# A vision tower on one core: attention rounds written out, and the last sixteen keys on column and row tiles

**Profiler page.** The page is one execution under the profiler, slowest core; times in us unless marked ns, Lnnn a source line. Parts: engine busy times, 40 slices in busy tenths (PEclk is TensorE's granted clock), DMA queues, the critical chain, the costliest instruction groups (busy, mean ns, idle before and its releaser), DMA issues. The chain is left out here.

```text
span 1074.6 us, 25726 instructions
## 1 busy us (share of the span) xinstructions
PE 978.8 (91%) x6544; PEld 852.9 (79%) x6545; DVE 677.2 (63%) x2717; ACT 655.7 (61%) x2261; POOL 650.9 (61%) x662
## 2 busy tenths in 40 slices
PE   6999879999999999999978975899898998989997
PEld 4787658888888888888876951789897988978987
DVE  2555556666666666666653548667676666766766
ACT  1333458888887878888873341456564555746665
POOL 1444446666666666666664416757576665766666
PEclk9999979999999999999995875899999999999999
DMA  8776043333333333333303000233232332323332
GB/s 329 244 247 234 29 149 103 102 99 99 99 105 108 106 105 115 105 102 100 101 1 125 2 1 20 93 118 122 92 119 94 114 119 90 118 91 117 119 121 89
DMA packets 37236, 119.43 MB, mean 111 GB/s; under 512 B 4090, under 2 KB 15610, under 8 KB 32762
## 3 DMA queue, kind: packets, MB, share of 16 engines
q1 hardware_dynamic: 35096, 113.05, 31.5%
q10 hardware_dynamic: 2018, 5.13, 1.2%
HBM read 112.56 MB, written 5.60 MB: 110 GB/s over the span
## 5 line engine op out<-in xcount | busy, mean ns | idle before, releaser
L1267 POOL TENSOR_TENSOR hidden_lo<-hidden,hidden_hi 128x384 fp32r<-128x384 f32 x216 | 240.1, 1112 | 129.1 <-ACT hidden_hi L1379 127.2
L757 ACT ACTIVATE probs<-probs,neg_max 128x144 f32<-128x144 f32 x576 | 230.5, 402 | 16.4 <-DVE neg_max L859 14.6
L1437 DVE TENSOR_TENSOR silu<-silu,gates 128x384 f32<-128x384 f32 x192 | 122.8, 639 | 98.4 <-ACT silu L1365 43.3
L1379 ACT ACTIVATE hidden_hi<-hidden 128x384 fp32r<-128x384 f32 x216 | 113.3, 524 | 74.0 <-DVE hidden L1408 66.7
L1365 ACT ACTIVATE silu<-g_ps 128x384 f32<-128x384 f32 x216 | 105.5, 488 | 85.0 <-PE g_ps L1307 83.6
L859 DVE CUSTOM_DVE_ANT_0 probs<-attn_ps,bias 128x144 f32<-128x144 f32 x512 | 130.9, 302 | 33.5 <-issue 33.4
L657 PEld LDWEIGHTS attn_ps<-k_sb,y 128*128 128x128 f32 x1024 | 139.5, 192 | 9.7
L657 PE MATMUL attn_ps<-k_sb,y 128*128 128x144 f32 x1024 | 142.4, 288 | 0.0
L598 POOL TENSOR_TENSOR probs<-probs,inv_sum 128x1152 f32<-128x1152 f32 x64 | 135.3, 2115 | 0.0
L1408 DVE TENSOR_TENSOR hidden<-silu,u_ps 128x384 f32<-128x384 f32 x216 | 119.5, 553 | 14.5 <-PE u_ps L1307 2.8
L364 PE MATMUL emb_ps<-patches,wt_sb 128*128 128x286 f32 x384 | 100.3, 412 | 10.4 <-DMA patches<-xp 10.4
(11 more groups left out here) (181 smaller groups left out, 2198.2 us busy)
## 6 DMA issues: line engine op xcount, KB each, us to landing
bias<-cb_dram SPq DMA_DIRECT2D x32, 1152.0 KB
gates<-gates_dram SPq DMA_DIRECT2D x96, 384.0 KB, 3.9
patches<-xp SPq DMA_DIRECT2D x32, 858.0 KB, 4.5
bias_rest<-cb_dram SPq DMA_DIRECT2D x64, 72.0 KB
out<-resid ACTq DMA_DIRECT2D x6, 768.0 KB, 3.8
gu_raw<-egu_t SPq DMA_DIRECT2D x1, 2176.0 KB, 8.2
down_raw<-ed_t SPq DMA_DIRECT2D x1, 1088.0 KB, 10.4
gates_dram<-gate_t_sb SPq DMA_DIRECT2D x18, 32.0 KB
```

The costliest lines, as they stand in the source:

```text
L757: a = act.activation(probs[:, par, m, t, :], probs[:, par, m, t, :], ACT.Exp, bias=neg_max[:, par, m, t:t + 1], scale=-1.0, accum_out=row_ ...
L1267: pool.tensor_tensor(hidden_lo[:, s, :], hidden[:, s % 2, :], hidden_hi[:, s, :].bitcast(F32), ALU.subtract).then_inc(hidden_split, 1)
L1379: act.activation(hidden_hi[:, s, :], hidden[:, s % 2, :], ACT.Identity).then_inc(hidden_high, 1)
L1437: dve.tensor_tensor(silu[:, s % 2, :], silu[:, s % 2, :], gates[:, bass.ds(b + s * XC, XC)], ALU.mult).then_inc(gates_free if last else ga ...
```

**Starting point.**

- median of three runs: 1079.01 us
- the profiled execution's own time: 1076.34 us
- its span: 1074.6 us
- TensorE busy: 978.8 us (91%)
- VectorE busy: 677.2 us (63%)
- ScalarE busy: 655.7 us (61%)
- GpSimd busy: 650.9 us (61%)
- instructions: 25726
- mean granted TensorE clock: 0.946

**Reference program.**

```python
q = x @ Wq.T                                  # x: layernorm(h), 64 x 144 x 128
k = x @ Wk.T
v = (x @ Wv.T).reshape(b, l, h, dh).transpose(0, 2, 1, 3)
scores = jnp.einsum('bld,hd,bsd->bhls', q, mixing, k)     # 8 heads over all 128 features
cb = jnp.einsum('bsd,hd->bhs', x, Wb)                     # a bias per key and head
probs = jax.nn.softmax((scores + cb[:, :, None, :]) / scale, axis=-1)
ctx = jnp.einsum('bhls,bhsd->bhld', probs, v)
h = h + ctx.transpose(0, 2, 1, 3).reshape(b, l, d) @ Wd.T + bd

shared_out = _swiglu(xf @ shared_gate_up.T) @ shared_down.T
_, sel = jax.lax.top_k(sigmoid(xf @ gate_w.T) + expert_bias, 3)
out = shared_out + sum of gating * expert_out over the 3 selected   # gating: normalised affinities
```

**Patch.** Rounds and expert steps are written out with constant addresses in place of the loops. The values of the last 16 keys are made with 32 moving columns (two heads) on each of four column tiles, from the last 16 columns copied twice instead of eight times; the first 128 keys' values read `xn` directly. Their contexts use four tiles of 32 rows by 32 columns. The key bias of both images goes to two column tiles of one bank, is copied by one ScalarE instruction and goes out in two transfers. The projection moves behind the first two groups of scores, the values' masking behind the first maxima; a memset per group of maxima is dropped. In the expert stage one transfer brings the gates of a unit instead of two.

```diff
-            x_st = sb3("x_st", [D, 2, 2, LM])
+            x_st = sb3("x_st", [D, 2, 2, 2 * LR])
-            v_rest = sb3("v_rest", [128, 2, 2, H, LR])
+            v_rest = sb3("v_rest", [128, 2, 2, 2, LR])
...
-                for j in range(3):
+                for j in range(PAIRS + 1):
                     one_round(j, j % 2)
-                with eng.Fori(1, PAIRS // 2 - 2) as i:
-                    one_round(i * 2 + 1, 1)
-                    one_round(i * 2 + 2, 0)
-                for j in range(PAIRS - 3, PAIRS + 1):
-                    one_round(j, j % 2)
...
-                def key_bias(p, m):
-                    pe.matmul(ps[0:H, 6 + m, PAIR:PAIR + L], wb4[:, :], xn[:, bass.ds(p * PAIR + m * L, L)],
-                              start=True, stop=True, skip_group_check=True).then_inc(cb_ready, 1)
+                def key_bias(p):
+                    for m in range(2):
+                        mm = pe.matmul(ps[32 * m:32 * m + 32, 6, PAIR:PAIR + L], wb4[:, :],
+                                       xn[:, p * PAIR + m * L:p * PAIR + (m + 1) * L],
+                                       start=True, stop=True, skip_group_check=True)
+                    mm.then_inc(cb_ready, 1)
...
                 def values(j):
...
-                    for part in range(2):
-                        for m in range(2):
-                            mm = pe.matmul(ps[:, 6, bass.ts(2 * part + m, D)], x_st[:, part, m, :], wv_sb[:, :],
-                                           start=True, stop=True, skip_group_check=True)
+                    for m in range(2):
+                        pe.matmul(ps[:, 6, bass.ts(m, D)], xn[:, j * PAIR + m * L:j * PAIR + m * L + LM], wv_sb[:, :],
+                                  start=True, stop=True, skip_group_check=True)
+                    for m in range(2):
+                        for q in range(4):
+                            mm = pe.matmul(ps[32 * q:32 * q + 32, 6, 2 * D + 32 * m:2 * D + 32 * m + 32], x_st[:, j % 2, m, :],
+                                           wv_sb[:, 32 * q:32 * q + 32], start=True, stop=True, skip_group_check=True)
...
-                    out_ = ps[:, 3 * m + 2, CTX_AT:CTX_AT + L]
-                    pe.matmul(out_, v_rest[:, par, m, :, :].rearrange("p h c -> p (h c)"), rest_t[:, m, :],
-                              start=True, stop=False, skip_group_check=True)
+                    for q in range(4):
+                        pe.matmul(ps[32 * q:32 * q + 32, 3 * m + 2, CTX_AT:CTX_AT + L],
+                                  v_rest[32 * q:32 * q + 32, par, m, :, :].rearrange("p o c -> p (o c)"),
+                                  rest_t[32 * q:32 * q + 32, m, :],
+                                  start=True, stop=False, skip_group_check=True)
...
                     if has(j, 0, PAIRS - 1):
                         values(j)
+                        scores(j, par, 0, 0)
+                        scores(j, par, 0, 1)
                     if has(j, 2, PAIRS):
                         project(j - 2)
-                    if has(j, 0, PAIRS - 1):
-                        scores(j, par, 0, 0)
-                        scores(j, par, 0, 1)
...
-                    for half in range(2):
-                        part = bass.ts(half, XT // 2)
-                        sp.wait_ge(gates_in[half], r * 16 + 16)
-                        sp.dma_start(gates[:, bass.ds(b + half * (XT // 2), XT // 2)],
-                                     gates_dram[bass.ds(i, 1), e - 1, part].partition_broadcast(D)
-                                     ).then_inc(gates_in[half], 16)
+                    sp.wait_ge(gates_in, r * 16 + 16)
+                    sp.dma_start(gates[:, bass.ds(b, XT)], gates_dram[i:i + 1, e - 1, :].partition_broadcast(D)
+                                 ).then_inc(gates_in, 16)
```

More of the change, by code:

```diff
@@ L214, in tower @@
         mix4 = sb("mix4", [D, H])
-        wb4 = sb("wb4", [D, H])
+        wb4 = sb("wb4", [D, 32])
         pow_sb = sb("pow_sb", [1, E])
@@ L434, in _ @@
                 dve.tensor_scalar(mix4[:, :], col_sb[:, 3:3 + H], 0.25, None, ALU.mult)
-                dve.tensor_scalar(wb4[:, :], col_sb[:, 3 + H:3 + 2 * H], 0.25, None, ALU.mult)
+                dve.memset(wb4[:, H:32], 0.0)
+                dve.tensor_scalar(wb4[:, 0:H], col_sb[:, 3 + H:3 + 2 * H], 0.25, None, ALU.mult)
                 for n in range(LOADS + 3):
@@ L452, in sem @@
                 return ctx.enter_context(nc.semaphore(name))
-            x_st = sb3("x_st", [D, 2, 2, LM])
+            x_st = sb3("x_st", [D, 2, 2, 2 * LR])
             q_sb = sb3("q_sb", [D, 2, L])
             k_sb = sb3("k_sb", [D, 2, 2, L])
-            cb_sb = sb3("cb_sb", [H, 2, L])
+            cb_sb = sb3("cb_sb", [64, L])
             bias = sb3("bias", [128, 2, 2, H, L])
@@ L469, in tower @@
             head_of = sb3("head_of", [128, H])
+            side_of = sb3("side_of", [128, 2])
             place_of = sb3("place_of", [128, LR])
-            max_note = sb3("max_note", [1, 6])
             neg_max = sb3("neg_max", [128, 2, 2, QT])
@@ L527, in t_stored_after, with rounds @@
                 eng.wait_ge(t_stored_v if mine else t_stored_s, j * len(order) + order.index((m, g)) + 1)
-            def rounds(eng, one_round):
-                for j in range(3):
-                    one_round(j, j % 2)
-                with eng.Fori(1, PAIRS // 2 - 2) as i:
-                    one_round(i * 2 + 1, 1)
-                    one_round(i * 2 + 2, 0)
-                for j in range(PAIRS - 3, PAIRS + 1):
+            def rounds(one_round):
+                for j in range(PAIRS + 1):
                     one_round(j, j % 2)
             def has(j, lo, hi):
-                return not isinstance(j, int) or lo <= j <= hi
+                return lo <= j <= hi
             @block.sync
@@ L545, in spread_bias @@
                 def spread_bias(p, par):
[L546 to L555, removed]
+                    after(sp, bias_in, p * 48)
+                    sp.wait_ge(cb_stored, p + 1)
+                    for m in range(2):
+                        sp.dma_start(cb_dram[m], cb_sb[32 * m:32 * m + H, :]).then_inc(cb_out, 16)
+                    after(sp, max_ready, (p - 1) * 6)
+                    sp.wait_ge(cb_out, p * 32 + 32)
                     sp.dma_start(bias[:, par, :, :, :], cb_dram.partition_broadcast(128)).then_inc(bias_in, 16)
@@ L566, in _ @@
                 spread_bias(1, 1)
-                rounds(sp, one_round)
+                rounds(one_round)
             @block.gpsimd
@@ L607, in _ @@
                 pool.wait_ge(masks_ready, 2)
-                rounds(pool, one_round)
+                rounds(one_round)
             @block.tensor
@@ L612, in queries @@
                 def queries(p):
-                    pe.matmul(ps[:, 6, 0:PAIR], wq_t[:, :], xn[:, bass.ds(p * PAIR, PAIR)],
+                    pe.matmul(ps[:, 6, 0:PAIR], wq_t[:, :], xn[:, p * PAIR:(p + 1) * PAIR],
                               start=True, stop=True, skip_group_check=True).then_inc(q_ready, 1)
                 def keys(p):
-                    pe.matmul(ps[:, 7, 0:PAIR], wk_t[:, :], xn[:, bass.ds(p * PAIR, PAIR)],
+                    pe.matmul(ps[:, 7, 0:PAIR], wk_t[:, :], xn[:, p * PAIR:(p + 1) * PAIR],
                               start=True, stop=True, skip_group_check=True).then_inc(k_ready, 1)
-                def key_bias(p, m):
-                    pe.matmul(ps[0:H, 6 + m, PAIR:PAIR + L], wb4[:, :], xn[:, bass.ds(p * PAIR + m * L, L)],
-                              start=True, stop=True, skip_group_check=True).then_inc(cb_ready, 1)
+                def key_bias(p):
[4 more added lines that the diff above has]
+                    mm.then_inc(cb_ready, 1)
                 def values(j):
@@ L631, in values @@
                     pe.wait_ge(y_by_v, (j + 1) * HV)
-                    for part in range(2):
-                        for m in range(2):
-                            mm = pe.matmul(ps[:, 6, bass.ts(2 * part + m, D)], x_st[:, part, m, :], wv_sb[:, :],
-                                           start=True, stop=True, skip_group_check=True)
+                    for m in range(2):
+                        pe.matmul(ps[:, 6, bass.ts(m, D)], xn[:, j * PAIR + m * L:j * PAIR + m * L + LM], wv_sb[:, :],
+                                  start=True, stop=True, skip_group_check=True)
+                    for m in range(2):
+                        for q in range(4):
+                            mm = pe.matmul(ps[32 * q:32 * q + 32, 6, 2 * D + 32 * m:2 * D + 32 * m + 32], x_st[:, j % 2, m, :],
+                                           wv_sb[:, 32 * q:32 * q + 32], start=True, stop=True, skip_group_check=True)
                     mm.then_inc(v_ready, 1)
                 def project(j):
[L639 to L643, removed]
+                    pe.wait_ge(k_stored, min(j + 3, PAIRS))
                     pe.wait_ge(ctx_stored, j * 2 + 2)
@@ L653, in scores @@
                         pe.wait_ge(y_by_p, j * 2 + 2)
```

(84 more changed lines are left out.)

**Forecast.** TensorE was taken to bound attention and the expert stage's steady units. From 1079 us, 19 us (0.6 us over 32 rounds) and 2 us for the experts came off: about 1058 us, range 1042 to 1070.

**After the run.** Faster: a run takes 3.7% less time than it did.

The kernel after took 1037.21 us (median of four runs, 1034.86 to 1040.3) against 1078.42 us of the kernel before (1073.04 to 1080.74). The ratio is 0.9626, with a 95% interval of 0.958 to 0.9672: 41 us less. The forecast was 1058 us.

What follows compares the result with a forecast made beforehand.

Steps and rivals of the forecast that it cites:

- The bound: Attention stage: TensorE is the limit, busy 383.4 of 394 us, so what shortens its stream counts in full.
- Its split: Attention round: key bias 0.3 us, contexts 0.4 us, values nothing; together 0.7 us, 0.1 us given back to waits.
- The two key-bias products put side by side: Attention round: 0.34 us each; on column tiles the pair takes about one of them, 0.3 us less.
- The diagonal tiles: Last keys' contexts in attention: four run concurrently, some 0.24 us instead of 0.44; two images, 0.4 us less.
- the forecast's way to a slower kernel: Attention: diagonal tiles don't overlap, 0.96 us for 0.44, about 0.6 us more per round, 1098 us; slower by over 1%: 0.05.
- The values gave nothing, as forecast: Attention values: four of eight passes go, sixteen of 32 columns come at perhaps 0.03 us each; nothing gained.
- Moving the projection and the masking: Attention: projection behind two score groups removes no wait, but VectorE gets first scores earlier and has less to do.
- Such waits: Attention round: 0.1 us given back to new waits, leaving 0.6 us over 32 rounds, 19 us.
- Writing the rounds out: Attention loop: gives little, since TensorE shows no gap at the loop's edge.
- the expert stage's term: Expert stage: static steps spare some register work, first units wait for gates, once 4.70 us; 2 us less.
- One gate transfer instead of two: Expert stage: lands a little later for the first tile; counted within the 2 us less.

**Why the prediction was right in its direction and too small.**

The main cause of the measured outcome (1078.42 to 1037.21 us) is a shorter TensorE stream per attention round. In the traces the mean round fell from 13.05 to 12.45 us and the attention stretch from 403.4 to 385.4 us: 18.0 of the 36.1 us between the two spans. The second cause is the written-out expert steps: 12.2 us. The forecast was 21 us less, 19 from attention and 2 from the experts.

- **The bound was read rightly.** TensorE had no room in attention, so its stream counted in full, and stayed the bound (busy 373.0 of 385.0 us). The forecast of 0.6 us per round, 19 us in all, was met by 18.0 us.
- **Its split was wrong.** The two key-bias products put side by side were priced at 0.3 us, the last keys' contexts on diagonal tiles at 0.4 us, the values at nothing. With the key bias alone put back as two separate products, with two copies, the kernel took 1051.15 us, 14 us more (nearer to 19 by the ratios to the kernel before, 0.9805 and 0.9626), and its round 12.96 us, 0.51 more. The merge pays beyond its own 0.31 us because the wide products on either side of the second narrow one also get shorter, by 0.10 us each. The Trainium skill, in "TensorEngine Tiling (Array Packing)", Key Properties, says that changing the tiling mode drains TensorE. The traces fit that: twelve full-width score passes took 1.57 us behind products of 32 columns and 1.47 us behind full-width ones. No run shows that a drain is what takes the 0.10 us.
- **The diagonal tiles** were forecast at 0.24 us each and took 0.37 or 0.38 against 0.44: about 0.12 us less for two images, not 0.4. They do overlap, so the forecast's way to a slower kernel, eight passes in a row at 0.96 us, did not come. (That way was also summed too low: 1.04 us more for two images, less 0.3 us for the key bias, is 0.74 us per round and not 0.6.) With values and contexts back in full width the kernel took 1043.98 us, 7 us more, and 0.20 of the 0.29 us that its round grew lay ahead of the key bias, with a longer wait for the wider masking on VectorE.
- **The values gave nothing, as forecast:** they take 0.09 us less, and the scores behind them 0.10 us more.
- **Moving the projection and the masking was nearly free.** The projection takes 0.63 us from start to start instead of 0.49. Some 0.10 of that is the price of standing right ahead of a narrow product, which the scores had paid before (1.56 us against 1.47). The other 0.04 us, an estimate from these figures, is a new wait: the key bias now starts 0.145 us after VectorE's masking in every round. Such waits were put at 0.1 us. So the right sum of 0.6 us came from errors that cancelled: 0.2 too little for the key bias, 0.28 too much for the contexts, 0.06 too much for waits. No run put the old order back, nor ScalarE's second context copy, which was moved too.
- **Writing the rounds out was rightly priced at nothing:** alone it gave a ratio of 0.9997 (0.9967 to 1.0027). The reading behind it, no gap at the loop's edge, was slightly off: the round that ends with the jump took 0.07 us more.
- **The failed step is the expert stage's term, 2 us.** In the traces the stage fell from 399.4 to 387.2 us. With only the expert steps written out, the kernel took 1058.97 us against 1073.46 us, ratio 0.9893 (0.9852 to 0.9934), and the stage 389.4 us. In the three traces with the expert loop the stage took 396.0 to 404.2 us, in the four without it 387.0 to 389.4. The forecast looked at one wait for gates of 4.70 us and priced only register work and the single transfer. What it passed over were VectorE's stands of 4.54, 3.86 and 3.51 us ahead of the first store after each jump back, with nothing to wait for. They fell to 0.37 us: such stands are in all three traces with the loop and in none without. The waits for gates, too, fell with the loop: from 34.9 to 18.0 us when only the steps were written out, to 8.4 us after the whole change. They also fell, to 23.2 us, with the single transfer alone, which saved no time. Before, TensorE stood 5.0 us in three waits behind the late stores and 9.3 us in five behind the gate waits; after, it stood in neither for over 0.4 us, but 6.5 us in two stands of its own. How the gain divides between stores and gates is therefore open. The Trainium skill, in "Runtime: NRT & Kernel Launch", Instruction fetch mechanics, says that a taken branch out of the prefetched window forces a fetch of the target before work goes on; the stands at the jump fit that, though no view here shows the fetch itself. No run took the jump away and kept the register addresses, so how the gain divides between these two is open as well.
- **One gate transfer instead of two** gave nothing: alone, 1074.2 against 1073.46 us, ratio 1.0024 (0.9995 to 1.0053).
- **What is left.** The two spans differ by 5.9 us outside attention and experts: 1.7 us ahead of attention (140.4 to 142.6 us in five other kernels built from the two) and 4.2 us between attention and experts (128.7 to 124.5 us). The second stretch took 121.5 to 125.1 us in the same five, and those with the old products (121.5, 121.8 and 125.1 us) do not differ from those with the new ones (121.8 and 124.6 us). It was long before at a granted clock of 0.69, against 0.72 to 0.76 in the others. That is scatter rather than an effect of the change. The medians differ by 5 us more than the spans (41.2 against 36.1) because the traced execution lay 2.1 us below its kernel's median before and 3.1 us above it after.
- **Part of the 41 us is the granted clock.** Over two other sets of runs, the kernel before took 1065.29 to 1070.17 us where its mean granted clock was 0.954 to 0.957, and 1073.49 to 1078.13 us at 0.945 to 0.947; its traced execution had 0.946. The kernel after took 1034.86 to 1040.3 us at 0.954 to 0.957. At like clocks the gain is thus about 31 us, an estimate from these runs, and close to the 18.0 and 12.2 us of the two stages. Against the forecast of 21 us the ten that are missing are the expert stage's.

**What to carry to other kernels.**

On an engine that is the bound, price a product from start to start together with its neighbours: a narrow product among wide ones costs about 0.1 us on either side as well, so merge narrow products or put them together before narrowing more of them. At a loop's edge, read each engine's first instruction of a pass: an idle time whose releaser is "issue", on the engine that feeds the bound, is what writing the loop out can take away. The attention loop had no such row, and writing it out gave nothing. Then read the trace again, as stands can turn up elsewhere: here two of over 3 us on TensorE.

**What was not expected of the hardware.**

- Two loops of one kernel behaved differently: the attention loop's jump cost 0.07 us per two rounds (13.02 and 13.09 us in turn), and written out all rounds took 13.08 us, with the wait for the rest rows at 0.38 instead of 0.29 us. At the expert loop's jump VectorE stood 3.5 to 4.5 us.
- Eight passes on 32 by 32 tiles with 144 columns took 0.37 or 0.38 us, where two full-width passes took 0.44 us. Sixteen passes of 32 columns took 0.27 us, where four full-width passes of 128 columns took 0.45 us.
- A wait of 3.59 us for gates on VectorE left TensorE standing for 1.20 us, in a step of 62.8 us. With the steps written out, TensorE itself stood 3.15 to 3.71 us in some steps with nothing to wait for; in the two traces with both loops, no such stand was over 1.25 us.
